# Gathers of a two-layer graph network: the wait moved off the gather, onto an event that looks two gathers ahead

**Profile.** How to read it: one execution, slowest core, us unless ns; L and a number is a source line. 1 busy time by engine, 2 the same in 40 slices (tenths; PEclk the granted TensorE clock), 3 DMA queues, 4 the chain that set the end, 5 groups by cost and what they waited for, 6 DMA issues and landing times. The chain is left out here.

```text
span 4250.0 us, 72828 instructions
## 1 busy us (share of the span) xinstructions
PE 3213.8 (76%) x17849; PEld 2853.1 (67%) x17849; DVE 2969.8 (70%) x9486; ACT 1277.9 (30%) x4181; POOL 3041.8 (72%) x3265
## 2 busy tenths in 40 slices
PE   6877677677677777777857777787888888888885
PEld 6766666666666666666636666676777777777774
DVE  6866676677677777777656666676667777677777
ACT  3000000000000000000234444454545555555555
POOL 5777777777777777777257777777777777777773
PEclk6555555555555555555675555555555555555555
DMA  5322222222222222222362222222222222222221
GB/s 186 102 69 70 59 70 70 59 71 70 70 70 64 67 70 71 70 71 60 129 227 48 58 58 48 58 58 48 58 58 58 58 57 49 58 58 58 58 49 36
DMA packets 172553, 300.26 MB, mean 71 GB/s; under 512 B 71719, under 2 KB 78235, under 8 KB 158844
## 3 DMA queue, kind: packets, MB, share of 16 engines
q0 software_dynamic: 100032, 105.03, 14.9%
q1 hardware_dynamic: 43526, 104.29, 6.6%
q10 hardware_dynamic: 28598, 86.26, 5.9%
HBM read 260.36 MB, written 34.99 MB: 69 GB/s over the span
## 5 line engine op out<-in xcount | busy, mean ns | idle before, releaser
L455 POOL DMA_INDIRECT ring<-Btab,idx x1563 | 1496.9, 958 | 527.2 <-DMA ring<-Btab,idx 419.8
L455 POOL DMA_INDIRECT ring<-Ztab,idx x1563 | 1479.4, 947 | 507.6 <-DMA ring<-Ztab,idx 406.2
L1354 PE MATMUL p_s<-ring,ohx 128*128 x3328 | 809.1, 422 | 158.8 <-issue 155.4
L1354 PEld LDWEIGHTS p_s<-ring,ohx 128*128 128x128 f32 x3328 | 737.1, 326 | 179.3 <-issue 179.3
L738 PE MATMUL p_s<-msg,oh 128*128 128x64 f32 x3328 | 756.7, 422 | 52.5 <-ACT msg L632 50.0
L738 PEld LDWEIGHTS p_s<-msg,oh 128*128 128x128 f32 x3328 | 726.1, 331 | 104.0 <-issue 104.0
L725 PE MATMUL p_m<-A,oht 128*128 x1664 | 436.4, 364 | 442.3 <-DVE full L860 434.0
L632 ACT ACTIVATE msg<-p_t 128x512 f32<-128x512 f32 x208 | 124.2, 597 | 1840.1 <-DVE p_t L866 1826.8
L730 PE MATMUL p_m<-W1c,eaT 65*128 65x128 f32 x1664 | 573.5, 448 | 25.7 <-DMA eaT<-in_eaT_in 25.7
L725 PEld LDWEIGHTS p_m<-A,oht 128*128 128x128 bf16 x1664 | 231.8, 139 | 522.5 <-issue 476.1
L1412 DVE TENSOR_REDUCE mslot<-p_x 128x8 f32<-128x1024 f32 x208 | 254.6, 1224 | 466.2 <-PE p_x L1339 465.0
(11 more groups left out here) (212 smaller groups left out, 3042.7 us busy)
## 6 DMA issues: line engine op xcount, KB each, us to landing
drow<-drow_d SPq DMA_DIRECT2D x53, 1024.0 KB
drow<-drow_d ACTq DMA_DIRECT2D x51, 1024.0 KB
eaT<-in_eaT_in ACTq DMA_DIRECT2D x208, 128.0 KB
Ztab<-Z_stage SPq DMA_DIRECT2D x49, 536.0 KB, 5.4
ring<-Btab,idx POOLq DMA_INDIRECT x1563
ring<-Ztab,idx POOLq DMA_INDIRECT x1563
xTB<-in_xTB_in SPq DMA_DIRECT2D x7, 448.0 KB, 7.3
Btab<-B_stage SPq DMA_DIRECT2D x7, 448.0 KB, 6.4
```

The lines of the kernel that those rows point to most:

```text
L455: e.indirect_dma_start(out=ring[:, place(t), :], out_offset=None, in_=table[:, :], in_offset=bass.IndirectOffsetOnAxis(ap=idx[:, t:t + 1], ...
L1354: last = e.matmul(pS[s % 2][h][:, j % 4, :], OHx[:, s % 2, j, :], ring[:, bass.ds(t, 1), 0:D + 1], start=True, stop=True)
```

**Starting point.**

- median of 3 runs: 4251.83 us (4250.42 to 4252.31)
- profiled execution, its own time: 4251.72 us
- its span: 4250.0 us
- busy: TensorE / VectorE / ScalarE / GpSimd: 3213.8 / 2969.8 / 1277.9 / 3041.8 us
- gathers of the first loop start: 31.4 to 2026.3 us
- gathers of the second loop start: 2186.8 to 4163.5 us
- granted TensorE clock: 0.52 of full speed from 31 to 200 us, 0.50 from 200 to 2026 us, 0.51 from 3000 to 3800 us

**Computes.**

```python
# layer 0 (first loop)
all_feat = concatenate([x[dst], x[src], edge_attr, u_per_node[dst]], axis=-1)
msg = relu(all_feat @ W1 + b1)
agg = segment_sum(msg, dst, num_segments=12500)
# layer 1 (second loop)
z_s, z_d = Z[src, etype], Z[dst, etype]
e = relu(sum(concatenate([z_s, z_d], 1) * attn[etype], axis=1))
ex = exp(e - segment_max(e, dst)[dst])
alpha = ex / segment_sum(ex, dst)[dst]
h_out = segment_sum(alpha[:, None] * z_s, dst)
```

**Modification.** In both loops the wait on `written` and the later wait on `summed` are taken from the gather. From the third gather on, five increments of a new semaphore `taken`, which nobody reads, stand ahead of it; the first of them carries the wait, and for one count of `written` less. The waits at the first tile of a sub-tile (`free`, `used`) stand ahead of these events. `summed` is passed to the function no more.

```diff
-def gathers(e, A, ring, table, idx, s_g, landed, used, summed, written, free={}):
+def gathers(e, A, ring, table, idx, s_g, landed, used, written, taken, free={}):
     ...
     for t in range(NT):
         s, j = divmod(t, O)
-        if t:
-            e.wait_ge(written, t)
         if s in free and j == 0:
             e.wait_ge(*free[s])
         if s >= RT and j == 0:
             e.wait_ge(used, s - RT + BEHIND + 1)
-
-        if s >= RT and j in (2, 4, 6):
-            e.wait_ge(summed, O * (s - RT + BEHIND - 1) + j)
+        if t > 1:
+            e.wait_ge(written, t - 1)
+            for k in range(5):
+                e.sem_inc(taken, 1)
         e.indirect_dma_start(out=ring[:, place(t), :], out_offset=None, in_=table[:, :],
                              in_offset=bass.IndirectOffsetOnAxis(ap=idx[:, t:t + 1], axis=0), engine_sem=written).then_inc(s_g[s % len(s_g)], 16)
         if s and j == min(3, NT - s * O - 1):
             counted(s - 1)
```

More of the change, by code:

```diff
@@ L521, in phase_layer0 @@
         A3v = A.A3[:, 0:NB, :].rearrange("p (q h) c -> p q h c", h=2)
-        names = "oht c m0 m1 full pre msg s acc landed written".split()
+        names = "oht c m0 m1 full pre msg s acc landed written taken".split()
         S = {n: sem("l0_" + n) for n in names}
@@ L554, in _ @@
         def _(e):
-            gathers(e, A, ring, A.Btab, idx, s_g, S["landed"], S["full"], S["acc"], S["written"], {XT0 // O: (T["a"], len(CHUNKS))})
+            gathers(e, A, ring, A.Btab, idx, s_g, S["landed"], S["full"], S["written"], S["taken"], {XT0 // O: (T["a"], len(CHUNKS))})
         @block.scalar
@@ L1269, in phase_layer1 @@
         pB = [pair[1][:, 512 - 3 * O:512].rearrange("p (j c) -> p j c", c=3) for pair in p_s]
-        names = "oht e ev ohe x m3 b ed ohx s0 s acc dve ex ty landed written".split()
+        names = "oht e ev ohe x m3 b ed ohx s0 s acc dve ex ty landed written taken".split()
         S = {n: sem("l1_" + n) for n in names}
@@ L1283, in _ @@
         def _(e):
-            gathers(e, A, ring, A.Ztab, idx, s_g, S["landed"], S["s"], S["acc"], S["written"])
+            gathers(e, A, ring, A.Ztab, idx, s_g, S["landed"], S["s"], S["written"], S["taken"])
         @block.scalar
```

**Estimate beforehand.** The prediction took GpSimd's gathers to bound both loops, with TensorE setting the end once their idle time went: 4,252 - 340 (first loop) - 200 (second loop), near 3,710 us, range 3,610 to 4,080.

**After the run.** About level: a run takes 0.3% more time than it did.

| | before | after |
|---|---|---|
| median | 4251.42 us (4247.91 to 4257.07, 15 runs) | 4263.68 us (4259.93 to 4269.44, 15 runs) |
| ratio, 95% interval | | 1.003 [1.0022, 1.0038] |
| profiled execution, its own time | 4251.72 us | 4272.27 us |
| its span | 4250.0 us | 4270.5 us |
| instructions in the trace | 72828 | 87057 |

The kernel became slower by 12.3 us, 0.3%.

A forecast was written before the change was run, and what follows sets the result against it.

The forecast's parts named there:

- GpSimd's gathers set the pace of both loops: Both edge loops: the gathers' period of 1.25 us gives 1,954 us for the 1,563 gathers of either loop; consumers wait.
- the 0.30 us between gathers is a wait for the gather before: Both loops: each gather idles 0.30 us, released by the descriptor count of the gather just before.
- the change lets a gather be handed over ahead: Both loops: handed over while its predecessor runs, wait and counts pass within 0.94 us; period falls to near 1.0 us.
- the 390 us expected of each loop: Each loop: 0.25 us saved times 1,563 gathers, as far as gathers alone decide; shrunk to about 340 and 200 us.
- The strongest way to the other side: Both loops: 0.30 us is any gather's starting cost; five events add 0.15 us to 3,126 gathers, about 4,720 us; slower 0.13.
- Its milder form: Both loops: the events just replace the old wait, leaving 4,250 us; chance of within 0.2% was 0.08.
- TensorE would then set the end at 434 and 249 us of waits given back: Matmuls of first and second loop: savings capped by their waits, 434 and 248.5 us, giving about 340 and 200 us.
- the dropped wait on summed tiles frees nothing by itself: Ring of gathered tiles: it is nowhere full while gathers set the pace, so dropping this wait gains nothing.

**Why the prediction was wrong.**

**That GpSimd's gathers set the pace of both loops: right.** Where a run changed the gathers' spacing, the whole kernel followed. Without any wait on the descriptor count the two rows of gathers took 57 us less and the kernel 61 us less. With spacing of 2.04 us for 1.249 the kernel took 6774 us.

**That the 0.30 us between gathers is a wait for the gather before, and that the change lets a gather be handed over ahead: wrong, and the step that failed.** To hand a gather over means that GpSimd's queue passes it on to be started and goes on to what stands behind it. The arrow in the rows names the last semaphore event before the start, and I read it as the thing that the gather could do without. Two facts stand against it. First, the kernel before already handed each gather over ahead, its wait with it: an event that stands behind a gather in its program runs 0.26 us before that gather starts. Where handing over ahead was made impossible, by letting the five events wait for the gather just before, the idle time was 1.10 us, and a gather started 0.75 us after the last event. Second, a gather handed over early with no wait of its own still starts 0.305 us after its predecessor. It does so with five events ahead, with one, with the wait looking three gathers ahead, and with no wait on the count and no counting event. With half the rows the 0.305 us were the same. So the 0.305 us are a fixed part of one gather following another here, and the 390 us expected of each loop didn't exist.

The Trainium skill, page "Perfetto Trace Analysis", section "DMA Instruction — SWDGE (GPSIMD)", has an instruction pushed into a wait queue, where its semaphores are awaited while the sequencer goes on; by its description the profiler's end is the writing of the last descriptor, and the instruction's binary ends later. The trace agrees with the first: events of a later gather run before an earlier one starts. That part of the 0.305 us is the rest of the binary would fit, but no run here separates it. The same page, section "GPSIMD Engine Instruction", advises timing such instructions by their start-to-start spacing. Here that is 1.249 us before and after, a figure that by itself calls no part of the period a wait.

**What made the kernel 12 us slower: the four counting events, which delay the handing over of every 96th gather.** In both kernels every 96th gather starts late. At each such gather the queue stands still for about 2.9 us and the gather starts 3.10 us after the last event ahead of it; what is done in that time is open. What shows as a stop is what the gather's lead over the end of its predecessor doesn't cover. The kernel before shows 1.62 us, the changed one 2.20, and 32 times the difference is 18.2 us of the 20.5 between the profiled spans. Some 8 us of it come with the first event, which carries the wait, and 10 with the four behind it. With these four alone taken out, 0.31 us left each stop and the kernel took 4247.65 us, ratio 0.9989 [0.998, 0.9998] to before in place of 1.003. That is 16.0 us less: 10 in the stops, and about 5, by one profile of each, in gaps where the event that waits for landed data ran late and the gather behind it started only 0.75 us after its own events. With them left in and one gather more of lead, the stops fell to 0.95 us and the ratio to 0.9941 [0.9924, 0.9957]. Elsewhere the events cost nothing that the spacing shows, since they run while a gather handed over earlier is starting. The prediction didn't have the stops at all: I read ordinary rows only, and no row with the longest gap. With a row of 1.62 us every 120 us among them, the delay of the events would have had a price.

**The strongest way to the other side, that the 0.30 us is the cost of starting any gather and the events run between gathers: right in both, wrong in the sum.** It added 0.15 us to every gather. The events do run between gathers, but their 78 ns each pass beneath the start of a gather already handed over. Its milder form, an unchanged 4,250 us, was close, with 0.08 given to it; the 0.3% measured fall under slower, which had 0.13, but by the stops and not by this way.

**That TensorE would then set the end at 434 and 249 us of waits given back: not reached, and not tested.** The waits stayed at 428 and 264 us. The run meant to come near that floor, with half the rows fetched, cut the gathers' busy time by only 3.5%.

**That the dropped wait on summed tiles frees nothing by itself: nothing speaks against it,** but it was not put back alone. The kernel with one event also has it dropped and is 4 us faster than before, with 11.5 us less of busy gathers. The kernel in which the gather carries its wait again, behind four counting events, has it dropped too, and there the gathers were busy 2.1 us longer than before. So the shorter gathers go with the wait on the count being off the gather; why is open.

**What to carry to other kernels.**

An idle gap of constant length before every instruction of an engine, with the same releaser in most of them, can be the instruction's own start; compare it where the release came much earlier before counting it as a wait. Instructions between gathers are free only while the next gather is already handed over, so list the longest gaps too, and ask how much lead each instruction takes away there. More lead is what paid: with no wait on the descriptor count and no counting event the kernel took 4191 us, ratio 0.986 [0.9845, 0.9875], and 42 of the 62 us between the spans are the stops that no longer show.

**What the runs showed of the hardware.**

- One gather of 128 rows after another, the second handed over ahead: 0.944 us busy and 0.305 us idle, with no, one, four or five counting events between them. With 64 rows 0.902 and 0.305 us.
- A gather not handed over ahead starts 0.748 us after the last event ahead of it, also in the kernel after, in its seven odd gaps.
- Events of GpSimd's queue stand 78 ns apart, 17 ns long each.
- Every 96th gather takes 3.10 us from the last event to its start, with one, four or five events between gathers, and handed over ahead or not. In the stretch with half the rows the stops came every 104 gathers and took 2.08 us. What is done in them is open. With no wait on the descriptor count none is seen; with three gathers ahead 0.949 us are left of a stop, less than one period of 1.249 us, so a lead of one gather more would cover it, and that kernel's queue does run further ahead.
